# Two graph layers on one core: a first edge sum on split rows in a ring of two blocks, and the second convolution multiplied group by group behind the second edge sum

## The diff under test

- First stage: ScalarE rounds each kept row to float32r (its high part), GpSimd subtracts to get the low part, and both are stored, so that a row of the gathered table is 2 KB in place of 1 KB. The second sum's table is set to zero here as well.
- First edge sum: GpSimd gathers the 2 KB rows into a ring of two blocks. TensorE multiplies in float32r, twice a chunk: 258 columns (high part and the ones that count the degree) and 256 columns (low part); before it was one float32 matmul of 257 columns. ScalarE's copy out of PSUM and GpSimd's accumulating DMA go. SyncE loads the window so far, VectorE adds PSUM to it one step later, and SyncE stores it.
- The transposes and products of the normed rows leave the dense layer, with the two tables stored from them. The second sum gathers the normed rows themselves. Behind it, group by group, TensorE transposes sums and normed rows (16 transposes) and multiplies both by the second convolution's weights (8 float32 matmuls of 500 columns); ScalarE copies to and from PSUM, and stores the result in columns.
- Batch norm is then a scale and shift by partition: ScalarE applies it with the relu, TensorE transposes back, VectorE reads PSUM. GpSimd's two whole-group operations of the routing stage go, as do the matmuls that spread the scale.

Some small buffers of the dense layer now share memory, with the waits that this needs. The core of the diff:

```diff
-            "kept": dram("kept_rows", (nodes, D)),
+            "kept": dram("kept_rows", (nodes, 2 * D)),
...
-            "rel": dram("rel_rows", (nodes, D)),
...
+            "oT": dram("second_out_columns", (D, nodes)),
...
+                    for table in (M["sum0"], M["sum1"]):
+                        rows = table[bass.ds(g * GRP, GRP) if not isinstance(g, int) else slice(g * GRP, g * GRP + GRP), :]
+                        sp.dma_start(rows.rearrange("(p j) c -> p (j c)", j=PER), zeros[0:SUB, 0:PER * table.shape[1]]).then_inc(zeroed, 16)
...
+                def high_part(g, j):
+
+                    act.wait_ge(kept_done, g * PER + (j + 1))
+                    apart(act, kept_out[j // 2], g * 16, S["started"])
+                    nc.scalar.activation(parts[:, j, 1, :], kept[:, j, :], ACT.Copy).then_inc(high_done, 1)
...
+                def low_part(g, j):
+
+                    apart(pool, high_done, g * PER + (j + 1), S["started"])
                     apart(pool, kept_out[j // 2], g * 16, S["started"])
-                    nc.gpsimd.tensor_tensor(kept[:, j, :], mask[:, :], slot_of(h, g, j)[:, D:2 * D], ALU.mult).then_inc(kept_done, 1)
+                    nc.gpsimd.tensor_tensor(parts[:, j, 0, :], kept[:, j, :], parts[:, j, 1, :], ALU.subtract).then_inc(low_done, 1)
...
-def gather_and_add(pool, nc, P, T, S, index, rows, win, table, sums, index_set, rows_in, rows_used, win_out, added):
...
-        pool.dma_start(sums[bass.ds(row, WIN), :], win, accum_op=ALU.add).then_inc(added, 16)
...
+    half = CH // 2
+    block = rows[:, bass.ds(b % 2, 1), :, :].rearrange("p a j d -> p (a j) d")
     with pe.Fori(0, windows):
         q = pe.snap(q_reg)
 
         pe.wait_ge(win_out, q)
         for j in range(CH):
-            pe.wait_ge(rows_in[j], b * 16 + 16)
-            if j % (CH // 2) == 0:
-                pe.wait_ge(sel_done, q * 2 + (j // (CH // 2) + 1))
-            nc.tensor.matmul(bank, sel[:, j, :], rows[:, j, :], start=j == 0, stop=j == CH - 1 and not onto).then_inc(rows_used, 1)
-        if onto:
-            ident, so_far, loaded, summed = onto
-            pe.wait_ge(loaded, q * 16 + 16)
-            nc.tensor.matmul(bank, ident, so_far, start=False, stop=True).then_inc(summed, 1)
+            if j % half == 0:
+                pe.wait_ge(rows_in[j // half], b * (16 * half) + 16 * half)
+                pe.wait_ge(sel_done, q * 2 + (j // half + 1))
+            nc = pe.bass
+            nc.tensor.matmul(bank, sel[:, j, :], block[:, j, D:], start=j == 0, stop=False)
+            nc.tensor.matmul(bank[:, 0:D], sel[:, j, :], block[:, j, 0:D], start=False, stop=j == CH - 1).then_inc(rows_used, 1)
         pe.reg_add(q_reg, q_reg, 1)
...
-def move_windows(act, nc, q_reg, windows, bank, win, rows_used, win_out, added):
...
-        nc.scalar.activation(win, bank, ACT.Copy).then_inc(win_out, 1)
...
-        index = sb("b_index", [128, 2, CH], I32)
-        rows = sb("b_rows", [128, CH, D + 1])
+        index = sb("b_index", [128, 4, CH], I32)
+        rows = sb("b_rows", [128, 2, CH, 2 * D + 2], F32R)
+        ones = sb("b_ones", [128, 2])
         at_base = sb("b_at_base", [128, WIN])
-        sel = sb("b_sel", [128, CH, WIN])
+        sel = sb("b_sel", [128, CH, WIN], F32R)
         win = sb("b_win", [128, D + 1])
+        so_far = sb("b_so_far", [128, D + 1])
...
+                def add_to_sums(b):
+                    with sp.Fori(0, windows) as w:
+                        q = sp.snap(q_reg)
+                        nodes = M["sum0"][bass.ds(window_row(sp, T, P, b, w), WIN), :]
+
+                        apart(sp, stored, q * 16, S["started"])
+                        apart(sp, win_out, q, S["started"])
+                        sp.dma_start(so_far[:, :], nodes).then_inc(loaded, 16)
+                        apart(sp, win_out, q + 1, S["started"])
+                        sp.dma_start(nodes, win[:, :]).then_inc(stored, 16)
+                        sp.reg_add(q_reg, q_reg, 1)
...
+                def gather(turn, r):
+
+                    b = turn * 4 + r
+                    apart(pool, index_set, b + 1, S["started"])
+                    for h in range(2):
+                        if not isinstance(b, int) or b > 0:
+                            apart(pool, rows_in[h], b * (16 * HALF), S["started"])
+                            apart(pool, rows_used, windows * (b - 1) * CH + (CH + (h + 1) * HALF), S["started"])
+                        for j in range(h * HALF, (h + 1) * HALF):
+                            nc.gpsimd.indirect_dma_start(out=rows[:, r % 2, j, 0:2 * D].bitcast(F32), out_offset=None, in_=M["kept"],
+                                                         in_offset=bass.IndirectOffsetOnAxis(ap=index[:, r, j:j + 1], axis=0)).then_inc(rows_in[h], 16)
...
-                def transpose_xl(g, k):
-                    if k == 0:
-                        pe.wait_ge(xl_done, g * PER + PER)
-                    else:
-                        pe.wait_ge(xlT_done, g * KD + 1)
-                    for j in range(PER):
-                        last = nc.tensor.transpose(mix_ps[:, j * SUB:(j + 1) * SUB], xl[:, j, k * 128:(k + 1) * 128], T["ident"][0:SUB, 0:SUB])
-                    last.then_inc(xlT_ps_done, 1)
-
-                def products(g, j):
-                    if j == 0:
-                        pe.wait_ge(xlT_done, g * KD + KD)
-                    else:
-                        pe.wait_ge(pr_done, g * PER + j)
-                    for k in range(KD):
-                        last = nc.tensor.matmul(mix_ps[0:SUB, :], xlT[:, k, j * SUB:(j + 1) * SUB], w_second[:, k, :], start=k == 0, stop=k == KD - 1)
-                    last.then_inc(pr_ps_done, 1)
...
+                def take_window(b=None):
+                    n = dve.snap(taken)
+
+                    dve.wait_ge(rows_used, n * CH + 3 * CH)
+                    dve.wait_ge(loaded, n * 16 + 16)
+                    apart(dve, stored, n * 16, S["started"])
+                    nc.vector.tensor_tensor(win[:, :], sum_ps[:, 0:D + 1], so_far[:, :], ALU.add).then_inc(win_out, 1)
+                    dve.reg_add(taken, taken, 1)
...
+                        edges_of_step(dve, e, begin, middle, end, NB, take_window, False)
                         if e + 1 < E0:
 
-                            edges_of_step(dve, e + 1, begin, middle, end, NB, sum_block)
+                            edges_of_step(dve, e + 1, begin, middle, end, NB, pick_block, pick_and_take)
...
-                        nc.gpsimd.indirect_dma_start(out=rows[:, r, j, :], out_offset=None, in_=M["rel"],
+                        nc.gpsimd.indirect_dma_start(out=rows[:, r, j, :], out_offset=None, in_=M["xl"],
...
+                def finish_group(g):
+                    pe.wait_ge(o_in, g * 32 + 32)
+                    for n, part in enumerate((o, xl)):
+                        for k in range(KD):
+
+                            pe.wait_ge(t_taken, g * (2 * KD) + (n * KD + k + 1))
+                            for j in range(PER):
+                                last = nc.tensor.transpose(t_ps[n][k][:, j * SUB:(j + 1) * SUB], part[:, j, k * 128:(k + 1) * 128], T["ident"][0:SUB, 0:SUB])
+                            last.then_inc(t_done, 1)
+                    pe.wait_ge(t_taken, g * (2 * KD) + 4 * KD)
+                    for m in range(KD):
+                        pe.wait_ge(out_taken, g * KD + (m + 1))
+                        for n in range(2):
+                            for k in range(KD):
+                                last = nc.tensor.matmul(out_ps[m][:, 0:GRP], w_second[:, k, n * D + m * 128:n * D + (m + 1) * 128], columns[n][:, k, :],
+                                                        start=n == 0 and k == 0, stop=n == 1 and k == KD - 1)
+                        last.then_inc(out_done, 1)
...
+                    act.dma_start(xl[:, :, :], M["xl"][bass.ds(g * GRP, GRP), :].rearrange("(j p) d -> p j d", p=SUB)).then_inc(o_in, 16)
+                    for n in range(2):
+                        for k in range(KD):
+                            act.wait_ge(t_done, g * (2 * KD) + (n * KD + k + 1))
+                            nc.scalar.activation(columns[n][:, k, :], t_ps[n][k][:, 0:GRP], ACT.Copy).then_inc(t_taken, 1)
+
+                    apart(act, oT_out, g * 16, S["started"])
+                    apart(act, stats_done, g * KD, S["started"])
+                    for m in range(KD):
+                        act.wait_ge(out_done, g * KD + (m + 1))
+                        nc.scalar.activation(half(oT, g)[:, m, :], out_ps[m][:, 0:GRP], ACT.Identity, bias=b_rel[:, m:m + 1]).then_inc(out_taken, 1)
+                    apart(act, out_taken, g * KD + 2 * KD, S["started"])
+                    act.dma_start(M["oT"][:, bass.ds(g * GRP, GRP)].rearrange("(k p) n -> p k n", p=128), half(oT, g)).then_inc(oT_out, 16)
...
+                        nc.vector.bn_stats(col_stats[:, k, bass.ds(g * 6, 6)], half(oT, g)[:, k, :]).then_inc(stats_done, 1)
...
-                def scale(g):
-
```

(109 more changed lines are left out.)

288 lines of the change are left out of this document (131 added, 157 removed).

## The program it belongs to

```python
h_self, h_neigh = feat @ W_self, feat @ W_neigh          # feat = layernorm(x)
summed = segment_sum(maxk(h_neigh, 32)[src], dst)        # first edge sum
x = x + h_self + summed / max(degree, 1)
x = x + eight_experts_of_three_layers(layernorm(x))      # all 8 for every node, gated
xl = layernorm(x)
agg = segment_sum(xl[src] * edge_weight[:, None], dst)   # second edge sum
out = agg @ W_rel.T + b_rel + xl @ W_root.T
out = relu(batchnorm_over_nodes(out))                    # needs all nodes
x = x + relu(out + xl)
x = x + routed_experts(layernorm(x))                     # each node to one of 8
```

## The kernel as it stood

| what | value |
|---|---|
| time, median of 3 | 6940.76 us (6932.41 to 6950.28) |
| profiled execution, its time | 6951.42 us |
| its span in the profile | 6949.9 us |
| mean granted TensorE clock | 0.849 of full speed |
| TensorE matmul busy | 5228.0 us (75%) |
| GpSimd busy | 4263.3 us (61%) |
| VectorE busy | 3396.7 us (49%) |
| ScalarE busy | 2052.2 us (30%) |
| DMA | 793.90 MB, mean 114 GB/s |

### Its profile

One profiled execution on the slowest core, in us unless ns is written; L12 is line 12 of the kernel. 1 busy time (PEld: TensorE's weight loads), 2 busy tenths in 40 slices (PEclk: granted clock), 3 DMA queues, 4 the chain that ended last, 5 costly groups with the idle time before them and its releaser, 6 DMA issues. The chain is left out here.

```text
span 6949.9 us, 110296 instructions
## 1 busy us (share of the span) xinstructions
PE 5228.0 (75%) x24268; PEld 4115.9 (59%) x24269; DVE 3396.7 (49%) x9184; ACT 2052.2 (30%) x3664; POOL 4263.3 (61%) x4352
## 2 busy tenths in 40 slices
PE   7656989989989899989897555555555565345998
PEld 3324777777777777777776444444444344335998
DVE  7752545554554554545544233333333333786676
ACT  3321444344444444444433000000000000444665
POOL 3446656656566566566551777777777776664554
PEclk8767999999999999999998777778777877557999
DMA  3333434433434334334332444444444444653221
GB/s 134 127 112 92 104 98 102 106 100 100 105 97 106 98 100 106 97 99 106 100 93 80 137 146 145 138 145 146 143 143 142 143 143 128 165 156 109 72 66 40
DMA packets 455761, 793.90 MB, mean 114 GB/s; under 512 B 84517, under 2 KB 321511, under 8 KB 455572
## 3 DMA queue, kind: packets, MB, share of 16 engines
q0 software_dynamic: 212096, 505.03, 27.9%
q1 hardware_dynamic: 226242, 257.33, 11.7%
q10 hardware_dynamic: 17233, 29.84, 1.2%
HBM read 594.17 MB, written 199.97 MB: 114 GB/s over the span
## 5 line engine op out<-in xcount | busy, mean ns | idle before, releaser
L650 POOL DMA_INDIRECT b_rows<-kept_rows,b_index x1664 | 1723.4, 1036 | 1211.0 <-PE b_sum_ps L720 762.5
L1458 POOL DMA_INDIRECT c_rows<-rel_rows,c_index x1664 | 1578.3, 948 | 663.4 <-issue 489.2
L1483 PE MATMUL c_sum_ps<-c_rows,c_sel 128*128 128x256 f32 x3328 | 1186.8, 520 | 887.4 <-DMA c_rows<-rel_rows,c_index 738.9
L1483 PEld LDWEIGHTS c_sum_ps<-c_rows,c_sel 128*128 128x128 f32 x3328 | 827.2, 260 | 1239.6 <-issue 684.9
L720 PE MATMUL b_sum_ps<-b_rows,b_sel 128*128 128x257 f32 x3328 | 943.7, 429 | 295.8 <-DMA b_rows<-kept_rows,b_index 148.2
L720 PEld LDWEIGHTS b_sum_ps<-b_rows,b_sel 128*128 128x128 f32 x3328 | 665.5, 209 | 538.0 <-DMA b_rows<-kept_rows,b_index 237.9
L1146 ACT ACTIVATE b_h_part<-b_h_ps,b_shift,b_g 128x500 fp32r<-128x500 f32 x800 | 613.8, 767 | 1114.1 <-PE b_h_ps L974 1114.1
L1290 DVE TENSOR_TENSOR b_h_part<-b_h_full,b_h_part 128x500 fp32r<-128x500 f32 x800 | 531.6, 677 | 440.9 <-ACT b_h_full L1146 439.2
L1535 DVE TENSOR_TENSOR c_win<-c_sum_ps,c_so_far 128x256 f32<-128x256 f32 x208 | 88.2, 424 | 1302.0 <-PE c_sum_ps L1483 1272.4
L1006 PE MATMUL b_y_ps<-first_of_Wo,b_h_part 128*128 128x256 f32 x3200 | 656.7, 298 | 21.6 <-DVE b_h_part L1290 17.9
L1282 DVE SCALAR_TENSOR_TENSOR b_acc<-b_y_ps,b_gate,b_acc 125x256 f32 (+1 forms) x800 | 349.4, 479 | 643.0 <-PE b_y_ps L1006 641.8
(11 more groups left out here) (251 smaller groups left out, 8141.5 us busy)
## 6 DMA issues: line engine op xcount, KB each, us to landing
sum<-b_win POOLq DMA_DIRECT2D x208, 128.5 KB
b_rows<-kept_rows,b_index POOLq DMA_INDIRECT x1664, 2.8
c_rows<-rel_rows,c_index POOLq DMA_INDIRECT x1664, 2.8
c_so_far<-sum SPq DMA_DIRECT2D x208, 128.0 KB, 2.2
sum<-c_win SPq DMA_DIRECT2D x208, 128.0 KB
expert_rows<-c_zeros ACTq DMA_DIRECT2D x32, 520.0 KB, 9.3
f_w<-in_L_ffn_w POOLq DMA_DIRECT2D x16, 1024.0 KB, 8.4
f_rows<-expert_rows SPq DMA_DIRECT2D x49, 260.0 KB, 2.7
```

Of the source, the lines that this page charges most:

```text
L650: nc.gpsimd.indirect_dma_start(out=rows[:, j, 0:D], out_offset=None, in_=table, in_offset=bass.IndirectOffsetOnAxis(ap=index[:, parity, j: ...
L1458: nc.gpsimd.indirect_dma_start(out=rows[:, r, j, :], out_offset=None, in_=M["rel"], in_offset=bass.IndirectOffsetOnAxis(ap=index[:, r, j:j ...
L1483: nc.tensor.matmul(sum_ps[:, r % 2, 0:D], sel[:, r % 2, j, :], rows[:, r, j, :], start=j == 0, stop=j == CH - 1).then_inc(rows_used, 1)
```

## Forecast, written ahead of the run

TensorE was taken to bound the dense layer, with the gathers close behind. Dense layer -725 and -10 us, second sum +30, routing -50 and first stage +50 sum to -705, so about 6235 us, range 6080 to 6480.

## Timing with the edit

Change in run time: +0.27%.

The changed kernel takes 6958.11 us (median of 20 runs) against 6939.79 us before (20 runs), ratio 1.0027 with a 95% interval of 1.0017 to 1.0038. So a change that was to bring 700 us cost some 18 us. The two profiled executions have spans of 6949.9 and 6951.6 us, and the traces, cut at the first and last instructions on the tiles of each stage, show where the time went. (The first instruction on `b_rows` writes constants into it; the first gather starts 1.9 us later before and 1.7 us later after.)

A forecast was written before the change was run, and what follows sets the result against it.

The forecast's parts named there:

- +50 us for the first stage: First stage: it gets GpSimd and ScalarE work and more stores, costing +50 us.
- Work taken from TensorE: Dense layer, first edge sum: float32r saves 20 us a group, products and transposes moved out 8.7, shorter waits up to 9.
- Two near limits that wait for each other in places: Dense layer: TensorE's 90 us and the gathers' 86 us a group give about 98 us, from 127.7; -725 us in all.
- The gathers as a near limit: First edge sum: gathers at 1.285 us each, 66.6 a group, take 86 us, close behind TensorE's 90.
- the rival of a gather that takes twice as long: First edge sum: 2 KB gathers take twice as long, 171 us a group, time near 8000 us; chance of slower 0.05.
- Second sum, forecast +30 us: Second edge sum: stays at the gathers' pace; some 14 us of TensorE work a group mostly fit idle time, +30 us.
- Routing, forecast -50 us: Routing: GpSimd's two 2.4 us operations go, VectorE's 3.04 us one shrinks, the ScalarE and TensorE chain lengthens; -50 us.

## Review

### Why the prediction was wrong

The forecast was 6235 us, 700 us less than before; the change made no such difference (6958.11 us, ratio 1.0027). **The main cause is the shape of the kernel's group transfers: 500 KB each between HBM and 125 partitions, of which the first stage had only 5 or 6 packets under way at once and moved 128 GB/s, while the DMA engines were busy for 0.35 on average.** The change adds 1 MB a group of such transfers to the first stage, and in the dense layer puts a load that VectorE waits for behind 1 MB of them in one queue. With nothing changed but these transfers cut into pieces of 112 and 13 partitions, same bytes and same queue, the kernel took 6709.61 us when it was done in the first stage and 6655.5 us when it was done in the dense layer. Two steps of the forecast failed: +50 us for the first stage, and 98 us a group for the dense layer.

1. *First stage, forecast +50 us for more work on GpSimd and ScalarE and more stores: wrong.* It grew by 214.9 us. The forecast had no row for its +50 us and didn't ask what the stage moves. It was bound by bytes before as well: 128 GB/s in both traces (at a share of 0.36 before and 0.35 after), 1.44 times the bytes in 1.46 times the time. Taking the splitting operations away left its end at 684.6 us, and moving the zero fill to another queue left it at 698.7 us; the cut into 112 and 13 partitions brought it to 441.5 us, and the rate to 198 GB/s.
   The Trainium skill, DMA: Bandwidth & Descriptors, section "Why a DMA increments its semaphore by 16 and not by 1", states that a transfer uses the largest number of engines, up to 16, that divides the slowest dimension of both its source and its destination. By that rule 125 partitions get 5 engines and 112 get 16. The trace agrees: an estimate from the rule is a share of 5/16 = 0.31, the stretch from 100 to 400 us has 0.35 with weight loads on 128 partitions among them, and 0.65 after the cut; and 5 or 6 packets are under way at once for 0.91 of the time, 11 or more for 0.63 of it after the cut. Which engine moved what the trace doesn't show.
2. *Work taken from TensorE, forecast 29 us a group for float32r in the edge sum and the products moved out: mechanism right, size about three quarters.* A group, by the first and last of the expert products over 25, went from 125.6 us ((3769.4 - 628.4) / 25) to 117.8 us ((3774.1 - 829.6) / 25). With the busy times of 1500 us (1364.79 and 1183.38) TensorE is busy for 114.3 us a group before and 92.9 after, 21 us less. A new chunk costs what the forecast said: its two matmuls start 0.12 us apart in the median, 0.24 us a chunk. The old one was overpriced. The forecast took 0.54 us from the busy time, but the old matmuls start 0.22 us apart, 0.44 us a chunk, so the saving is nearer 13 us a group than 20.
3. *"Two near limits that wait for each other in places", 98 us a group: the step that failed in the dense layer.* It set a price on TensorE's own work and on the gathers' pace and none on the new running sum. Adding a window was an accumulating DMA of GpSimd's queue, for which the trace shows no engine waiting; now it is a load, an addition on VectorE and a store, and the load stands in SyncE's queue behind the next group's two loads. VectorE waited 276.7 us of 1500 for it, and TensorE 250.8 us for the selection that VectorE makes next; the granted clock was 0.90 in place of 0.96. Three runs each take one thing away. What each leaves of the stall:

| what was changed | dense layer, us | pair of group loads, issue to last packet, us | window loads over 15 us to the addition | VectorE's wait for window loads, whole stage, us |
|---|---|---|---|---|
| nothing | 3093.9 | 21.0 | 24 of 208 | 501.2 |
| group transfers in ScalarE's queue, and the next window load 11.7 us behind them, not 2.4 | 2814.8 | 23.5 | 4 | 142.6 |
| gathers of 1 KB rows (one run) | 2795.8 | 14.6 | 1 | 223.6 |
| cut into 112 and 13 partitions | 2789.7 | 11.4 | 1 | 199.5 |

   Each gives 279 to 304 us. The gains don't add up, as each shortens the same 24 long waits (one of them, in the first group, stays long in every run): they need group loads ahead in the queue that are slow, and these are slow both by their shape and by the 2 KB gathers on the same engines.
4. *The gathers as a near limit: not reached as forecast.* A gather of 2 KB rows keeps GpSimd busy for 978 ns, one of 1 KB rows in the same kernel for 977, so the rival of a gather that takes twice as long did not come. The doubled bytes did cost, in another place: the DMA share from 1000 to 2500 us went from 0.40 to 0.62, and with 1 KB rows the stall was short.
5. *Second sum, forecast +30 us: about right*, +18.9 us. The matrix products of the second convolution found room in TensorE's idle time; the gathers set the pace as before (GpSimd is busy with them for 1579.6 us, 1578.3 before).
6. *Routing, forecast -50 us: half of it*, -21.9 us. VectorE's operation on 125x4 elements that took 3040 ns beside GpSimd's two large ones takes 170 ns without them, but VectorE now waits 86.8 us in 400 for the columns that TensorE transposes back, through ScalarE.

Open: the shape of the transfers explains 304 of the 525 us by which the dense layer missed its forecast. Even with the cut its stage takes 2789.7 us, where the forecast had 2569, and a group takes 106.0 us, not 98. In that trace VectorE still waits 117.2 us in 1500 for window loads and TensorE 114.3 for the selection; what a window load issued further ahead would bring wasn't tried. Nor were both cuts run together; if their gains add up, an estimate from the two runs is 6958 - 248 - 303 = 6407 us.

### What to carry to other kernels

When a change adds transfers, look at the stage's GB/s beside its DMA share: a rate that stands still at a low share, with long issue times on the queue, pointed here to the transfers' shape, and each added byte cost time. Before a step that nobody waits for becomes load, add and store, ask what stands ahead of that load in its queue and who waits behind it; VectorE waited some 20 us a group here, and of the 21 us a group saved on TensorE only 8 came out as time. Cut tiles of 125 partitions into 112 and 13 when their transfers matter. Read what a matmul costs from the distance between two starts and not from busy time over count.

### What the runs showed of the hardware

- The same bytes on the same queue moved at 198 GB/s in place of 128 when each transfer of 125 partitions was issued as 112 and 13. The packets took as long as before (84 ns for 2 KB); 11 or more were under way at once for 0.63 of the time, in place of 5 or 6 for 0.91.
- An issue on SyncE's queue can take 8 us and more: a window load behind 1 MB of group loads took 8.67 us, and at most 9857 ns; with the group loads cut the most was 383 ns. The time falls on what comes next in the queue: a load of weights took 8.19 us to issue behind a load on 125 partitions and 0.40 us behind the cut one.
- Splitting the load over two issuing queues did nothing for the first stage (124 GB/s with the zero fill on ScalarE's queue, 5 or 6 packets of both queues under way at once for 0.89 of the time). In the dense layer it took 279 us off; it changed not how long the group loads took (23.5 us for a pair, 21.0 before) but what waited behind them (the moment of the loads moved too).
- An indirect gather of 128 rows cost GpSimd 978 ns with 2 KB rows and 977 ns with 1 KB rows.
